# f32 in place of split f16 for the normed rows and the q, k, v and router weights of part A

## What was changed

The q, k, v and router weights of part A stay in f32, the transposed normed rows are copied once, in f32, by ScalarE, and each product is one f32 matmul. The durations in `WORK` from which the order is planned are changed with it.

```diff
--- before.py
+++ after.py
@@ -99,7 +99,7 @@
            maxT_psum=1, negmax_ready=0, st_psum=NQ, exp_done=NQ, pv_psum=NQ, o_norm=2, oT_psum=1, oT_ready=1, attn_psum=1)
 
 
-COUNT_A = dict(scattered=16 * NT, spread_ready=2, rstd_ready=2, x_loaded=16, tdnn_psum=1, h0T_ready=1, h0_psum=1, h_ready=1, hn_ready=2, hnT_psum=2, hnT_hi=2, hnT_lo=2, qk_psum=H0,
+COUNT_A = dict(scattered=16 * NT, spread_ready=2, rstd_ready=2, x_loaded=16, tdnn_psum=1, h0T_ready=1, h0_psum=1, h_ready=1, hn_ready=2, hnT_psum=2, hnT_ready=2, qk_psum=H0,
                qk_hi=2 * H0, qk_lo=2 * H0, q_copied=16 * H0 // 2, k_copied=16 * H0 // 2, v_psum=NT, v_ready=NT,
                smax_psum=H0 * NT // 2, max_done=H0 * NT // 2, maxT_psum=1, negmax_ready=1, st_psum=NT * H0,
                exp_done=NT * H0, pv_psum=H0, sums_ready=H0, u_ready=H0, sums_loaded0=32, sums_loaded1=32, sums_loaded2=32,
@@ -150,15 +150,15 @@
 TURN = ((1,), (("PE", .9), ("ACT", .5)))
 WORK = {
     "tdnn": [((1,), (("PE", 3.1), ("ACT", .5))), ((1,), (("SP", .05), ("PE", .9), ("ACT", .5)))],
-    "norm0": [((1,), (("DVE", 2.2), ("POOL", .6), ("DVE", 1.1))), TURN, ((1,), (("DVE", 1.1),))],
-    "qkv": ring(H0, 4, (("PE", .48), ("ACT", .97), ("SP", .05), ("DVE", 1.1))) + [((4,), (("PE", .65), ("ACT", .6)))] * NT,
+    "norm0": [((1,), (("DVE", 2.2), ("POOL", .6), ("DVE", 1.1))), TURN, ((2,), (("DVE", .5),))],
+    "qkv": ring(H0, 4, (("PE", .65), ("ACT", .97), ("SP", .05), ("DVE", 1.1)), 2) + [((4,), (("PE", .85), ("ACT", .6)))] * NT,
     "maxima": [((1, 4), (("PE", .33), ("DVE", .92)))] + ring(H0 * NT // 2, 2, (("PE", .33), ("DVE", .92)), start=1)
     + [((1, 2), (("PE", .5), ("ACT", 2.7)))],
     "heads": attention0(),
     "out0": [((8,), (("DVE", 1.3),)), ((1, 6), (("PE", .8), ("DVE", .6))), ((2, 7), (("PE", .8), ("DVE", .6))),
              ((3, 8), (("PE", .8), ("DVE", .6))), ((1, 2, 3, 6), (("PE", 3.2),)), ((6,), (("DVE", 1.3),)),
              ((1, 5), (("PE", .8), ("DVE", .6))), ((1, 3), (("PE", 1.1), ("DVE", .75)))],
-    "norm1": [((1,), (("DVE", 1.7), ("POOL", .6), ("DVE", 1.1))), TURN, ((1,), (("DVE", .55),))],
+    "norm1": [((1,), (("DVE", 1.7), ("POOL", .6), ("DVE", 1.1))), TURN],
     "route": [((1,), (("PE", 1.0), ("DVE", 1.7))), ((1,), (("ACT", .25),)), ((2,), (("PE", .5),)), ((1, 2), (("DVE", 1.6),)),
               ((1,), (("POOL", 3.0),))],
     "combine": [((1,), (("POOL", 3.0), ("X", 2.0))), ((1,), (("DVE", 1.1),))],
@@ -282,13 +282,13 @@
         gateT_all = dram("gateT_all", [B, E, T])
 
         PLAIN = ["c_rows", "c_heads", "c_heads_hi", "c_sel0", "c_part", "c_ident", "c_rank", "lng", "lnb", "qkg", "m1_b1", "m1_b2",
-                 "tokW", "tokb", "Wo", "Wq1", "Wk1", "Wv1", "Wp1", "Wqkv2", "Wo2", "c_live", "c_part16", "c_first", "c_deep", "c_upto", "c_spread", "c_count"]
+                 "tokW", "tokb", "Wo", "Wq", "Wk", "Wv", "m0_Wg", "Wq1", "Wk1", "Wv1", "Wp1", "Wqkv2", "Wo2", "c_live", "c_part16", "c_first", "c_deep", "c_upto", "c_spread", "c_count"]
         MASKS = {"c_band_q": ("bandq", BF16), "c_band_k": ("bandk", BF16), "c_later_q": ("laterq", BF16),
                  "c_later_k": ("laterk", BF16), "c_before": ("before", F16), "c_pick": ("pick", F16)}
         res = {n: sb(n, list(w[n].shape)) for n in PLAIN}
         mask = {n: sb(MASKS[n][0], list(w[n].shape), MASKS[n][1]) for n in MASKS}
 
-        SPLIT = ["Wq", "Wk", "Wv", "m0_Wg", "m1_Wg"]
+        SPLIT = ["m1_Wg"]
         hi = {n: sb(n + "_hi", list(w[n].shape), F16) for n in SPLIT}
         lo = {n: sb(n + "_lo", list(w[n].shape), F16) for n in SPLIT}
 
@@ -343,7 +343,6 @@
             z.hn = own("hn", [P, NT, C])
 
             z.hT = own("hT", [P, HALF + TP + HALF])
-            z.hT_hi, z.hT_lo = (z.hT[:, TP // 2 * i:TP // 2 * i + TP // 2].bitcast(F16) for i in range(2))
             z.rows_in = own("rows_in", [P, NT, C])
             z.xf = z.rows_in[:].rearrange("p t c -> p (t c)")[:, 0:T_IN]
             z.stats, z.mv = own("stats", [P, NT, 6]), own("mv", [P, NT, 2])
@@ -635,14 +634,6 @@
             def _(pe):
                 mm, tr = nc.tensor.matmul, nc.tensor.transpose
 
-                def mm3(to, a, b, start=True, stop=True):
-                    mm(to, a[0], b[0], start=start, stop=False)
-                    mm(to, a[0], b[1], start=False, stop=False)
-                    return mm(to, a[1], b[0], start=False, stop=stop)
-
-                def weights(n, at):
-                    return hi[n][at], lo[n][at]
-
                 def tdnn(z):
                     s = z.s
                     if z.k:
@@ -667,9 +658,8 @@
                     return stage
 
                 def await_hnT(z, k):
-                    pe.wait_ge(z.s["hnT_hi"], z.at("hnT_hi", k + 1))
-                    pe.wait_ge(z.s["hnT_lo"], z.at("hnT_lo", k + 1))
-                    return z.hT_hi, z.hT_lo
+                    pe.wait_ge(z.s["hnT_ready"], z.at("hnT_ready", k + 1))
+                    return z.hT[:, 0:TP]
 
                 def qkv(z):
                     s = z.s
@@ -678,13 +668,13 @@
                         if i >= 4:
                             pe.wait_ge(s["qk_hi"], z.at("qk_hi", 2 * (i - 3)))
                             pe.wait_ge(s["qk_lo"], z.at("qk_lo", 2 * (i - 3)))
-                        mm3(bank[:, z.b + i % 4, 0:TP], weights("Wk" if i % 2 else "Wq", np.s_[:, tile(i // 2)]), x)\
+                        mm(bank[:, z.b + i % 4, 0:TP], res["Wk" if i % 2 else "Wq"][:, tile(i // 2)], x, start=True, stop=True)\
                             .then_inc(s["qk_psum"], 1)
                         yield
                     for t in range(NT):
                         pe.wait_ge(s["qk_hi"], z.at("qk_hi", 2 * t + 10))
                         pe.wait_ge(s["qk_lo"], z.at("qk_lo", 2 * t + 10))
-                        mm3(bank[:, z.b + t, :], (x[0][:, tile(t)], x[1][:, tile(t)]), weights("Wv", np.s_[:, :]))\
+                        mm(bank[:, z.b + t, :], x[:, tile(t)], res["Wv"][:], start=True, stop=True)\
                             .then_inc(s["v_psum"], 1)
                         yield
 
@@ -774,7 +764,7 @@
                     for t in range(NT):
                         to = bank[:, z.b + 3, E * t:E * t + E]
                         mm(to, ones[:, 0:P], bias["m0_bg"][:], start=True, stop=False)
-                        i = mm3(to, (x[0][:, tile(t)], x[1][:, tile(t)]), weights("m0_Wg", np.s_[:, :]), start=False)
+                        i = mm(to, x[:, tile(t)], res["m0_Wg"][:], start=False, stop=True)
                     i.then_inc(s["logits_psum"], 1)
                     yield
                     pe.wait_ge(s["chosen"], z.at("chosen", 1))
@@ -807,7 +797,7 @@
                 def norm(k):
                     def stage(z):
                         act.wait_ge(z.s["hnT_psum"], z.at("hnT_psum", k + 1))
-                        fn(z.hT_hi, bank[:, z.b + 1, 0:TP], ACT.Copy).then_inc(z.s["hnT_hi"], 1)
+                        fn(z.hT[:, 0:TP], bank[:, z.b + 1, 0:TP], ACT.Copy).then_inc(z.s["hnT_ready"], 1)
                         yield
                     return stage
 
@@ -903,13 +893,10 @@
                                                 ALU.subtract, ALU.mult)
                         i.then_inc(z.s["hn_ready"], 1)
                         yield
-                        dve.wait_ge(z.s["hnT_psum"], z.at("hnT_psum", k + 1))
-                        dve.wait_ge(z.s["hnT_hi"], z.at("hnT_hi", k + 1))
-                        lower(z.hT_lo, bank[:, z.b + 1, 0:TP], z.hT_hi).then_inc(z.s["hnT_lo"], 1)
                         if k == 0:
                             dve.wait_ge(z.s["hn_ready"], z.at("hn_ready", 1))
                             link(z, v.tensor_tensor(z.h[:], z.h[:], z.hn[:], ALU.add))
-                        yield
+                            yield
                     return stage
 
                 def qkv(z):
```

## The program it belongs to

```python
h = _L0_tok_ref(x, L0_tok_W, L0_tok_b)                 # 5 taps, relu
h = h + _L0_attn_ref(_layernorm(h, axis=-1), L0_attn_Wq, L0_attn_Wk, L0_attn_Wv, L0_attn_Wo)
h = h + _L0_ffn_ref(_layernorm(h, axis=-1), L0_ffn_Ws, L0_ffn_bs, L0_ffn_W1, ...)
h = h + _L1_attn_ref(_layernorm(h, axis=-1), ...)
h = h + _L1_ffn_ref(_layernorm(h, axis=-1), ...)
# _L0_attn_ref: q, k, v = x @ W.T, 8 heads of 64
dots = jnp.einsum('bhqd,bhkd->bhqk', q, k) * scale
attn = jax.nn.softmax(dots, axis=-1)
out = jnp.einsum('bhqk,bhkd->bhqd', attn, v)
return jnp.einsum('bne,ce->bnc', out, Wo) + x
# _L0_ffn_ref: one expert of 8 for each row
logits = xt @ Ws + bs
routes = jnp.argmax(jax.nn.softmax(logits, axis=-1), axis=-1)
```

## Baseline

| what | us |
|---|---|
| median of 3 runs | 2733.73 |
| the profiled execution, its span | 2714.39, 2712.3 |
| 400 to 800 us (part A): TensorE busy | 350.97 |
| the same stretch: VectorE, ScalarE busy | 221.69, 208.40 |
| the same stretch: granted TensorE clock | 0.85 |
| TensorE waits for row maxima (L930) before L701, 30 to 1040 us | 48.2 |
| first product of part A (L651) starts | 32.03 |

### One profiled run, no edit

How to read it: one execution, slowest core, us unless ns; L and a number is a source line. 1 busy time by engine, 2 the same in 40 slices (tenths; PEclk the granted TensorE clock), 3 DMA queues, 4 the chain that set the end, 5 groups by cost and what they waited for, 6 DMA issues and landing times. The chain is left out here.

```text
span 2712.3 us, 33637 instructions
## 1 busy us (share of the span) xinstructions
PE 2289.2 (84%) x12396; PEld 1440.9 (53%) x12396; DVE 1169.9 (43%) x2871; ACT 1109.4 (41%) x2321; POOL 350.5 (13%) x412
## 2 busy tenths in 40 slices
PE   2888888888888857948778878888786999999999
PEld 1444445445545435836556655566554566666665
DVE  4554555654555624534565455555552111111111
ACT  2545555445554432313333333333332444444443
POOL 2010000010000010031121112111200111111111
PEclk8888888888888878977787787787876999999999
DMA  4000000000010001120000000000000111111111
GB/s 151 14 24 18 21 24 21 18 21 21 21 25 17 15 7 54 56 80 10 9 15 10 13 9 11 14 13 9 10 12 21 68 36 50 57 57 57 40 46 35
DMA packets 62502, 82.11 MB, mean 30 GB/s; under 512 B 12334, under 2 KB 57062, under 8 KB 59782
## 3 DMA queue, kind: packets, MB, share of 16 engines
q1 hardware_dynamic: 57670, 65.47, 8.3%
q0 software_dynamic: 4672, 14.51, 1.7%
HBM read 50.16 MB, written 13.83 MB: 24 GB/s over the span
## 5 line engine op out<-in xcount | busy, mean ns | idle before, releaser
L1818 ACT ACTIVATE s_arena<-bank,s_m_b 128x371 f32<-128x371 f32 x512 | 254.9, 571 | 345.1 <-PE bank L1774 345.1
L1783 PE MATMUL bank<-s_arena,s_down 128*128 128x371 f32 x1024 | 340.7, 474 | 0.0
L1842 DVE TENSOR_TENSOR s_arena<-bank,s_arena 128x371 f32<-128x371 f32 x128 | 69.7, 545 | 532.3 <-PE bank L1783 532.3
L732 PE MATMUL bank<-s_arena,s_V 128*128 128x371 f32 (+1 forms) x768 | 267.6, 484 | 14.4 <-ACT s_arena L854 14.4
L1783 PEld LDWEIGHTS bank<-s_arena,s_down 128*128 128x128 f32 x1024 | 190.1, 190 | 102.4
L732 PEld LDWEIGHTS bank<-s_arena,s_V 128*128 128x128 f32 (+1 forms) x768 | 141.3, 192 | 99.6 <-issue 31.3
L930 DVE TENSOR_REDUCE s_Mx<-bank 128x2 f32<-128x742 f32 x192 | 171.6, 923 | 24.5 <-PE bank L701 22.5
L1772 PE MATMUL bank<-s_arena,s_up_hi 128*128 128x371 f16 x512 | 165.5, 323 | 7.5 <-DMA s_arena<-yT_lo_all 7.5
L701 PE MATMUL bank<-s_arena 64*128 64x371 f16 x384 | 123.4, 422 | 51.2 <-DVE s_Mx L930 48.2
L1774 PE MATMUL bank<-s_arena,s_up_lo 128*128 128x371 f16 x512 | 165.5, 323 | 0.0
L1773 PE MATMUL bank<-s_arena,s_up_hi 128*128 128x371 f16 x512 | 165.5, 323 | 0.0
(11 more groups left out here) (286 smaller groups left out, 4262.2 us busy)
## 6 DMA issues: line engine op xcount, KB each, us to landing
s_arena<-gateT_all SPq DMA_DIRECT2D x16, 1484.0 KB, 6.5
s_arena<-s_arena SPq DMA_DIRECT2D x160, 96.0 KB, 2.1
s_down<-in_m_W POOLq DMA_DIRECT2D x4, 2048.0 KB, 8.2
s_arena<-sorted_x SPq DMA_DIRECT2D x54, 64.0 KB, 1.8
sorted_y<-s_arena SPq DMA_DIRECT2D x54, 64.0 KB, 1.5
s_rows_in<-in_x SPq DMA_DIRECT2D x16, 187.5 KB, 2.4
s_h0T<-s_arena SPq DMA_DIRECT2D x128, 1.5 KB
out<-s_h_all SPq DMA_DIRECT2D x32, 64.0 KB
```

What stands on the lines that cost most here:

```text
L732: n = mm(bank[:, z.b + 3, 0:T], z.V[0:ROWS[k], k, hd // 2, D0 * (hd % 2):D0 * (hd % 2) + 2 * D0], z.P[0:ROWS[k], hd % 2, k, :], start=k == ...
L1783: i = mm(bank[:, 4 + n % 2, 0:T], down[:, e, c, :], d.hid[:, c, :], start=c == 0, stop=c == FC - 1)
L1818: nc.scalar.activation(d.hid[:, c, :], hid_bank(n, c), ACT.Gelu_apprx_tanh, bias=res["m1_b1"][:, e, c:c + 1]).then_inc(s["gelu_done"], 1)
```

## Timing with the edit

The edit cost 2.6% of the run time.

The changed kernel took 2803.16 us (median of 4 runs, 2798.46 to 2812.21) beside 2732.22 us for the kernel before: a ratio of 1.0264, interval 1.0233 to 1.0294. It is slower by 70.9 us, and outside the predicted range.

The account below looks back on a forecast made before the run. The prediction took TensorE as nearest to its limit in part A, busy 351 of 400 us. Half of 40 us of longer products, +20, less 6 and 2 us, was summed as +12 us: 2745.5 us, between 2722 and 2768.

Parts of the forecast that it names:

- The planned order of the stages changes too, which can move the sum by some microseconds either way.: In part A, the changed plan order was given no term of its own, only some microseconds faster or slower.
- The 40 us of longer products: On TensorE in part A, f32 q, k, v and router products add 2.5 us a sequence, 40 us for 16.
- I count half: TensorE's idle gaps beside copies and subtractions take part of the 40 us of longer products, so +20 us counts.
- The router at an estimated 0.2 us: On TensorE in part A, the three f32 router products of a sequence together add an estimated 0.2 us.
- 2.5 us at the granted 0.85.: The added TensorE work per sequence, about 2.1 us at full clock, becomes 2.5 us at the granted clock of 0.85.
- 6 us of relief for VectorE in the maxima: Removing 17.7 us of VectorE subtractions shortens TensorE's waits for the row maxima in part A, 6 us less.
- 2 us of start-up: Before the first product, VectorE no longer makes f16 low parts of Wq, Wk, Wv and router, about 2 us less.
- The sum: For the whole kernel, +20 us of products less 6 and 2 us was written as +12 us, giving 2745.5 us.

## Review

### Why the prediction was wrong

The prediction was 2745.5 us, up to 2768; the kernel took 2803.16 us. It had the direction, not the size. The loss has two causes, and each cost time when it was made without the other. The f32 products in the old order of the pieces gave a ratio of 1.0169. The new order of the pieces with the old f16 products gave 1.0191, a wait of its own included. Together, in the changed kernel, they made 1.0264.

- **"The planned order of the stages changes too, which can move the sum by some microseconds either way."** This step failed most. The new order with the old products took 2777.24 us, beside 2716.73 us for the kernel before, and ended part A 53 us later. Of these, up to an estimated 25 us (16 times 1.6) are a wait that only this kernel has: in it the router waited for a low part that the other kernels make elsewhere or not at all. One move was made without that wait: the next sequence's front end now stands ahead of the last row maxima. Made alone, for 10 of the 16 sequences, it ended part A 36 us later (ratio 1.0119), 3.4 us for each steady sequence. The front end no longer covers ScalarE's broadcast of the maxima, so TensorE waits 2.8 us for it in each sequence. In the changed kernel the clock falls to 1.2 GHz inside this wait and stays there 6.8 us, over the score products.
- **The 40 us of longer products.** The size of one was right: 0.65 us for an f32 product of 384 columns against 0.49 us for three f16 ones. In a steady sequence of the changed kernel the q, k, v and router products take 9.5 us, 6.6 before (the time from one start to the next, added up): 2.9 us, or 46 us for 16. The term was 2.5 us, or 40.
- **"I count half."** This failed. With the products alone changed, in the old order, part A ended 46 us later, more than the full 40. A steady sequence took 3.4 us more. With v put back to f16, 2.2 of these returned: the three v products had taken 4.4 us, in a stretch of 3.4 us at 1.2 GHz that then was gone, and take 2.7 us at full clock. The 1.2 us left are about what the eight q and k products add (8 times 0.16). With the router put back nothing returned, and v alone in f32, beside f16 q and k products, cost nothing in a steady sequence. So no fixed share of the products shows, and the largest part of the loss was one more stretch at the lower clock. In the changed kernel the v products ran at full clock (2.8 us), and its added stretch stands behind the broadcast. How the cost of the products shares out there is not shown.
- **The router at an estimated 0.2 us.** To the start of the next product, three f32 products of 8 columns and their bias products took 1.5 us a sequence, nine f16 ones and theirs 0.6. The term was more than four times too small, but it lies where TensorE waits for VectorE's maxima, and putting it back changed 61.4 us a sequence to 61.4.
- **"2.5 us at the granted 0.85."** The step took the clock as fixed. A sequence spent 17.1 of 58.0 us at 1.2 GHz before and 23.9 of 64.9 us after; the time at 2.4 GHz, 41 us, did not change. Products that the change does not touch got slower: the front end's take 6.0 us in place of 5.0, the score products at the start of the heads 0.31 us each in place of 0.16. Of the 6.9 us added to a sequence, 2.9 are the changed products and 0.9 are waits (6.9 us before, 7.8 after: the new 2.8 us for the broadcast came mostly in place of 2.2 us for the maxima). The 3.1 left are untouched products, mostly at the lower clock: 1.0 in the front end, 1.8 in the twelve score products behind the broadcast and 0.3 in the transposes between them.
- **6 us of relief for VectorE in the maxima.** The 17.7 us of subtractions went, and nothing came back: from 400 to 800 us the wait for the maxima went from 37.8 to 27.6 us, and the new wait for the broadcast took 16.9.
- **2 us of start-up.** The first product started at 31.94 us, 32.03 before: 0.1 us. VectorE had lost the four subtractions, but its chain began 1.8 us later (the 3.56 us fill of KB at 25.31 in place of 23.52, after the loads).
- **The sum.** 2733.73 us and 12 make 2745.7 us, where 2745.5 was written.

Open is what makes the clock fall inside the v products. It was read beside f32 q, k and router products in the old order, not without them, and not in the changed kernel. Also open is why the sequence time moves in steps: 61.4 us came out for three different edits, 58.0 for two kernels. The two causes do not add up to the whole: 3.6% against 2.64% in the ratios, and 46 and 53 us against 81 in part A. The wait that only the kernel with the new order and the old products has, an estimated 25 us at most, could account for this, but that is not shown, as no kernel with the new order and the old products was run without it.

### What to carry to other kernels

When a change goes with new durations in a plan that orders the work, print the new order and compare it with the old before summing any products: the piece that used to hide another engine's long operation may have moved. Measure the two apart, new arithmetic in the old order and old arithmetic in the new order, and look in each trace for waits that neither kernel has. Where TensorE spends part of each round at 1.2 GHz, take the cost of a change from the time at either level in that round, and not from a mean clock, since untouched products pay as well.

### What the runs showed of the hardware

The clock of TensorE fell from 2.4 to 1.2 GHz in the middle of three f32 products of 512 columns, at 852.4 us, with TensorE busy without a gap since 847.7; the last wait before that was one of 0.50 us. This was in the kernel with the f32 products in the old order. The stretch at 1.2 GHz lasted 3.4 us, and the three products took 4.4 us in place of the 2.7 us that they took at full clock with f16 q and k products beside them. The changed kernel did not show this fall: there the three took 2.8 us. The Trainium skill, "TensorE: Matmul & The Clock Gate", section "What's actually happening", says that the throttled clock is the default state and that activity releases it. The traces agree in the row maxima, where TensorE waits up to 1.3 us (before) or 1.5 us (after) a time and the clock is 0.50. The fall inside the v products, with no wait for 4.7 us ahead of it, does not agree with it.

An f32 product of 8 columns with 128 columns of stationary data took 0.43 us from its start to the next bias product at 1.2 GHz (894.58 to 895.01), beside 0.50 us for its two weight loads (313 ns median for one); an f16 one started 0.03 us before the next. At 384 columns an f32 product took 4/3 of three f16 ones (0.65 against 0.49 us). The Trainium skill, "FP8 and Floating Point Precision", section "TensorE Precision Notes", counts four passes for true f32, and 0.65 us for 384 columns against 0.16 us for one f16 product agrees with it.
